# A bidirectional scan in four fused layers: the sum of the two directions' y is moved from VectorE in the output stage to TensorE in the scan

**Trace summary.** One profiled execution on the slowest core, in us unless ns is written; L12 is line 12 of the kernel. 1 busy time (PEld: TensorE's weight loads), 2 busy tenths in 40 slices (PEclk: granted clock), 3 DMA queues, 4 the chain that ended last, 5 costly groups with the idle time before them and its releaser, 6 DMA issues. The chain is left out here.

```text
span 2506.4 us, 31177 instructions; the slowest of 8 cores (2477.7 to 2506.4 us)
## 1 busy us (share of the span) xinstructions
PE 2056.0 (82%) x11878; PEld 1098.2 (44%) x11878; DVE 1779.8 (71%) x1525; ACT 1157.0 (46%) x1874; POOL 1154.4 (46%) x572
## 2 busy tenths in 40 slices
PE   7986368788778888878775749849999999999998
PEld 3332134444444444545443214414333332567776
DVE  1898269999999999999997457761666662134443
ACT  3664356656575757574753020011144546044443
POOL 0242169999999999999996012222200000000000
PEclk9898679999999999999999867875899999589999
DMA  2367973627181617171712956610000000000000
GB/s 62 101 239 235 236 149 95 188 58 198 44 204 43 213 43 206 51 205 51 202 35 55 309 108 105 97 21 0 0 1 1 1 1 1 1 1 7 8 1 13
DMA packets 113763, 224.77 MB, mean 90 GB/s; under 512 B 43744, under 2 KB 48912, under 8 KB 113232
## 3 DMA queue, kind: packets, MB, share of 16 engines
q1 hardware_dynamic: 113616, 222.78, 33.8%
HBM read 151.73 MB, written 71.01 MB: 89 GB/s over the span
## 5 line engine op out<-in xcount | busy, mean ns | idle before, releaser
L714 POOL TENSOR_TENSOR b_hid<-b_hid,b_c_row 128x1024 f32<-128x1024 f32 x240 | 566.2, 2366 | 50.5 <-ACT b_carry L767 29.5
L860 PE MATMUL b_p_op<-b_diag_b,b_dtx_t 128*128 128x128 f32 x3072 | 396.9, 283 | 165.1 <-DVE b_hid L821 156.9
L860 PEld LDWEIGHTS b_p_op<-b_diag_b,b_dtx_t 128*128 128x128 f32 x3072 | 362.1, 194 | 329.3 <-DVE b_hid L821 184.4
L704 POOL TENSOR_TENSOR b_inp<-ahead_room,b_b_row 128x1024 f32<-128x1024 f32 x192 | 454.5, 2367 | 8.9 <-DMA b_b_row<-row_scratch 8.9
L899 PE MATMUL b_p_y<-b_hid,kept_ident 64*64 64x512 f32 x3072 | 373.2, 596 | 7.1 <-POOL b_hid L714 6.2
L821 DVE TENSOR_TENSOR_SCAN b_hid<-b_decay,b_carry,b_p_op 128x1024 f32<-128x1024 f32 x144 | 336.0, 2333 | 2.7 <-PE b_p_op L860 1.5
L821 DVE TENSOR_TENSOR_SCAN b_hid<-b_p_op,b_carry,b_inp 128x1024 f32<-128x1024 f32 x144 | 336.4, 2336 | 0.0
L767 ACT ACTIVATE b_carry<-b_hid 128x1 f32<-128x1 f32 x384 | 76.3, 199 | 336.1 <-DVE b_hid L821 332.4
L1615 DVE TENSOR_REDUCE g_part_max<-g_p_s 128x1 f32<-128x1024 f32 x128 | 155.4, 1221 | 98.2 <-PE g_p_s L1722 97.2
L763 ACT ACTIVATE b_decay<-ahead_room,ahead_a_neg 128x1024 f32<-128x1024 f32 x192 | 217.7, 1134 | 0.0
L763 ACT ACTIVATE b_p_op<-ahead_room,ahead_a_neg 128x1024 f32<-128x1024 f32 x192 | 211.6, 1102 | 0.1
(11 more groups left out here) (215 smaller groups left out, 2995.3 us busy)
## 6 DMA issues: line engine op xcount, KB each, us to landing
b_c_row<-row_scratch SPq DMA_DIRECT2D x80, 512.0 KB, 16.7
b_b_row<-row_scratch SPq DMA_DIRECT2D x64, 512.0 KB, 16.7
xs_scratch<-a_xs SPq DMA_DIRECT2D x16, 768.0 KB, 5.7
dt_scratch<-a_dt SPq DMA_DIRECT2D x16, 768.0 KB, 7.0
dtx_scratch<-a_dtx SPq DMA_DIRECT2D x16, 768.0 KB, 5.8
ahead_room<-dt_scratch SPq DMA_DIRECT2D x24, 512.0 KB, 3.6
ahead_room<-dtx_scratch SPq DMA_DIRECT2D x24, 512.0 KB, 3.6
ahead_room<-xs_scratch SPq DMA_DIRECT2D x24, 512.0 KB, 5.5
```

The source lines that it names most:

```text
L704: pool.tensor_tensor(inp[:, turn % NI, :], dtx[:, g % 2, :], b_row[:, i, :], ALU.mult).then_inc(s["input_pool"], 1)
L714: pool.tensor_tensor(h, h, c_row[:, i, :], ALU.mult).then_inc(s["product_pool"], 1)
L860: mm = pe.matmul(p_op[:, u % NS, block_of(b)], dtx_t[:, g % 2, block_of(b)], diag_b[:, k, block_of(b)], start=True, stop=True)
```

**Starting point.**

- time, median of 3 runs: 2497.54 us (2494.06 to 2499.16)
- the profiled execution: 2508.26 us; span of its slowest core 2506.4 us
- spans of the 8 cores: 2477.7 to 2506.4 us
- PE / DVE / ACT / POOL busy: 82% / 71% / 46% / 46% of the span
- DMA: 224.77 MB, mean 90 GB/s

**Computes.**

```python
x_in = jnp.concatenate([x_norm, x_norm[:, ::-1]], axis=0)      # both directions
out2 = _mamba(x_in, W_in, conv_w, conv_b, W_xproj, W_dt, b_dt, A_log, D, W_out)
out_fwd, out_rev = (out2[:Bb], out2[Bb:, ::-1])
out = (out_fwd + out_rev) * 0.5 + x_flat
# inside _mamba:
def step(h, inp):
    dt_t, B_t, C_t, x_t = inp
    h = jnp.exp(dt_t[:, :, None] * A) * h + (dt_t * x_t)[:, :, None] * B_t[:, None, :]
    y_t = jnp.einsum('ben,bn->be', h, C_t)
    return (h, y_t)
y = ys.transpose(1, 0, 2) + xr * D
y = y * jax.nn.silu(z)                                         # the gate
return y @ W_out
```

**Modification.** In the 12 groups of the reversed direction the forward y of the same positions is loaded into the `xs` buffer once `skip` has read x. Between the states 12 and 13 of the group, `add_forward` adds it into `p_y`, read backwards along the positions, by four identity matmuls. The load of the next group's x then waits for `added` and moves from the start of the group's transfers to behind dtx and dt (and ahead of `load_c`). So the reversed y in DRAM holds the sum. The output stage loads that and the gate, and VectorE makes one pass, gate times y; the gate gets 3 buffers (before 2), y 3 (before 3 forward and 2 reversed).

```diff
--- before.py
+++ after.py
@@ -554,7 +554,7 @@
         s = {k: sem("b_" + k) for k in (
             "a_exp", "a_neg", "made", "ident", "sel", "kept_zeroed", "kept_loaded", "diag_d", "xs", "c1",
             "b_turn", "b_t", "diag_b", "x_turn", "dtx_t", "spread", "decay", "input_pool", "input_pe", "scan",
-            "product_dve", "product_pool", "summed", "skip", "carried", "y_out", "sp_go")}
+            "product_dve", "product_pool", "summed", "skip", "forward", "added", "carried", "y_out", "sp_go")}
         b_loaded = [sem(f"b_row{n}") for n in BY_GPSIMD]
         c_loaded = [sem(f"b_c_row{n}") for n in POOL_STATES]
         own = list(s.values()) + b_loaded + c_loaded + list(ahead.sems.values())
@@ -616,6 +616,19 @@
             c, e = g // EB, g % EB
             return dram[c // NC, c % NC, :, e, :]
 
+        def forward_turn(g):
+
+            return g - GROUPS // SEQ
+
+        def backwards(g):
+
+            return g >= GROUPS // SEQ
+
+        def forward_of(g):
+
+            c, e = g // EB, g % EB
+            return (SEQ * NC - 1 - c) * EB + e
+
         def row(c, r):
 
             src = row_d[c // NC, c % NC, r:r + 1, :]
@@ -633,6 +646,12 @@
 
             def load_x(g):
                 sp.dma_start(xs[:, :], part(xs_d, g)).then_inc(s["xs"], 16)
+
+            def load_forward(g):
+                f = forward_of(g)
+                hold(sp, s["sp_go"], y_stored, (f + 1) * Y_EACH)
+                hold(sp, s["sp_go"], s["skip"], g + 1)
+                sp.dma_start(xs[:, :], part(y_d, f)).then_inc(s["forward"], 16)
 
             def store_y(g):
                 hold(sp, s["sp_go"], s["y_out"], g + 1)
@@ -656,7 +675,9 @@
                 c, e = g // EB, g % EB
                 if g:
                     store_y(g - 1)
-                if g + 1 < GROUPS:
+                if backwards(g):
+                    load_forward(g)
+                elif g + 1 < GROUPS:
                     hold(sp, s["sp_go"], s["skip"], g + 1)
                     load_x(g + 1)
                 if e == 0 and c + 1 < CHUNKS:
@@ -677,6 +698,9 @@
                     sp.dma_start(dtx[:, g % 2, :], part(dtx_d, g + 2)).then_inc(s[f"dtx{g % 2}"], 16)
                     hold(sp, s["sp_go"], s["decay"], (g + 1) * NST)
                     sp.dma_start(dt[:, g % 2, :], part(dt_d, g + 2)).then_inc(s[f"dt{g % 2}"], 16)
+                if backwards(g) and g + 1 < GROUPS:
+                    hold(sp, s["sp_go"], s["added"], forward_turn(g) + 1)
+                    load_x(g + 1)
                 if e == EB - 1 and c + 2 < CHUNKS:
                     hold(sp, s["sp_go"], s["spread"], (c + 1) * EB * len(VECTOR_STATES))
                     ahead.load_c(sp, bc_d, c + 2, s[f"c{c % 2}"])
@@ -891,9 +915,18 @@
                                    xs[half(i), m * TT:(m + 1) * TT], start=True, stop=False)
                 mm.then_inc(s["skip"], 1)
 
+            def add_forward(g):
+                pe.wait_ge(s["forward"], (forward_turn(g) + 1) * 16)
+                for i, j, m in quarters:
+                    mm = pe.matmul(p_y[half(j), i, :], ident[half(i), half(i)],
+                                   xs[half(i), (1 - m) * TT:(2 - m) * TT][:, ::-1], start=False, stop=False)
+                mm.then_inc(s["added"], 1)
+
             def add_state(u):
                 if u % NST == 0:
                     skip(u // NST)
+                if u % NST == NST - 3 and backwards(u // NST):
+                    add_forward(u // NST)
                 wait_product(pe, u)
                 for i, j, m in quarters:
                     mm = pe.matmul(p_y[half(j), i, :], ident[half(i), half(i)],
@@ -942,16 +975,14 @@
         def sb(name, shape, dt=FP32):
             return ctx.enter_context(nc.sbuf_tensor("c_" + name, shape, dt))
 
-        DF, DR, DG, DP, DC = 3, 2, 2, 2, 2
+        DR, DG, DP, DC = 3, 3, 2, 2
         XT = L // 4
-        room = ahead.room[:, 0:(DF + 1) * EB * TT].rearrange("p (i e t) -> p i e t", i=DF + 1, e=EB)
-        yf, gt = room[:, 0:DF], (room[:, DF], sb("gt", [128, EB, TT])[:, :, :])
+        gt = ahead.room[:, 0:DG * EB * TT].rearrange("p (i e t) -> p i e t", i=DG, e=EB)
         yr = sb("yr", [128, DR, EB, TT])
         xc = sb("xc", [128, L])
         p_o = ctx.enter_context(nc.psum_tensor("c_p_o", [128, DP, 2, TT], FP32))
         p_c = ctx.enter_context(nc.psum_tensor("c_p_c", [128, DC, TT], FP32))
-        s = {k: sem("c_" + k) for k in ("x0", "x1", "x2", "x3", "f0", "f1", "f2", "r0", "r1", "g0", "g1", "both", "gated",
-                                        "mm", "out", "mm_c", "conv", "cut0", "cut1", "cut2", "st0", "st1",
+        s = {k: sem("c_" + k) for k in ("x0", "x1", "x2", "x3", "r0", "r1", "r2", "g0", "g1", "g2", "gated", "mm", "out", "mm_c", "conv", "cut0", "cut1", "cut2", "st0", "st1",
                                         "padded", "sp_go", "pool_go")}
         block = ctx.enter_context(nc.Block())
 
@@ -975,15 +1006,12 @@
 
                 j, jr = tile(c), c
                 sp.wait_ge(y_stored, (SEQ * NC if c >= 1 else SEQ * NC - 1) * EB * Y_EACH)
-                freed(sp, s["mm"], c, DF, 2)
-                sp.sem_inc(s["sp_go"], 1)
-                sp.dma_start(yf[:, c % DF, :, :], y_d[0, j // 2, :, :, j % 2 * TT:(j % 2 + 1) * TT]).then_inc(s[f"f{c % DF}"], 16)
-                freed(sp, s["both"], c, DR)
+                freed(sp, s["gated"], c, DR)
                 sp.sem_inc(s["sp_go"], 1)
                 sp.dma_start(yr[:, c % DR, :, :], y_d[1, jr // 2, :, :, jr % 2 * TT:(jr % 2 + 1) * TT]).then_inc(s[f"r{c % DR}"], 16)
-                freed(sp, s["gated"], c, DG)
+                freed(sp, s["mm"], c, DG, 2)
                 sp.sem_inc(s["sp_go"], 1)
-                sp.dma_start(gt[c % DG], gate_d[j, :, :, :]).then_inc(s[f"g{c % DG}"], 16)
+                sp.dma_start(gt[:, c % DG], gate_d[j, :, :, :]).then_inc(s[f"g{c % DG}"], 16)
                 if c * TT % XT == 0:
                     i = j * TT // XT
                     for h in range(2):
@@ -1028,13 +1056,9 @@
             def step(T):
                 c = T
                 if active(c):
-                    i = c % DF
-                    stored(dve, s[f"f{i}"], c + DF, DF, 16)
                     stored(dve, s[f"r{c % DR}"], c + DR, DR, 16)
-                    dve.tensor_tensor(yf[:, i, :, :], yf[:, i, :, :], yr[:, c % DR, :, ::-1], ALU.add).then_inc(s["both"], 1)
-                    reach(dve, s["both"], c, 1, 1)
                     stored(dve, s[f"g{c % DG}"], c + DG, DG, 16)
-                    dve.tensor_tensor(yf[:, i, :, :], yf[:, i, :, :], gt[c % DG], ALU.mult).then_inc(s["gated"], 1)
+                    dve.tensor_tensor(gt[:, c % DG], gt[:, c % DG], yr[:, c % DR, :, ::-1], ALU.mult).then_inc(s["gated"], 1)
                 c = T - 1
                 if active(c):
                     cols = slice(tile(c) * TT, (tile(c) + 1) * TT)
@@ -1059,7 +1083,7 @@
                 freed(pe, s["out"], c, DP, 2)
                 for h in range(2):
                     for e in range(EB):
-                        mm = pe.matmul(p_o[channels(h), c % DP, h, :], kept.w_out[:, e, rows_of(h)], yf[:, c % DF, e, :],
+                        mm = pe.matmul(p_o[channels(h), c % DP, h, :], kept.w_out[:, e, rows_of(h)], gt[:, c % DG, e, :],
                                        start=(e == 0), stop=(e == EB - 1))
                     mm.then_inc(s["mm"], 1)
```

**After the run.** The kernel now needs 0.66% more time.

| | before | after |
|---|---|---|
| time, median | 2497.54 us | 2514.96 us (2509.32 to 2519.52, 5 runs) |
| ratio | | 1.0066, interval 1.0042 to 1.0090 |
| the profiled execution; span of its slowest core | 2508.26; 2506.4 us | 2509.34; 2507.5 us |
| scan, from its second chunk on (start of the first to start of the last odd state's scan there) | 897.3 us on each of the 8 cores (897.2 to 897.4) | 905.7 to 919.3 us, mean 911.6 |
| output stage, last scan to last convolution | mean 102.1 us | mean 84.9 us |

The kernel became slower, by 0.66%. Ratios, and the times of the experiments, are of executions at undisturbed clock. The profiled execution of after is one of the two fastest of its five and that of before is longer than all five timed ones (at most 2502.61 us), so the two spans look more alike than the two medians.

A forecast was written before the change was run, and what follows sets the result against it. VectorE was taken to bound the scan and loads the output stage, with TensorE the limit there afterwards. Terms -10 + 2 + 11 gave about 3 us; stalls discounted to 7 gave -1 to -2: 2496 us, range 2484 to 2509.

The forecast's parts named there:

- The place of the loss: Scan, three chunk ends (groups 14, 17, 20): x load stands behind the row loads; 11 us lost on VectorE.
- a case for the other side: Scan: queue delays x more than estimated, or additions break TensorE's order every group; 2508 us; chance of slower 0.28.
- The cost of each stall: Scan, each of three chunk ends: the input product ends late and VectorE loses 3.6 us.
- the term that TensorE would make up: Scan, between skip product and input product: 3 us of x's 6.6 us delay is made up, 3.6 us lost.
- The discount from 11 to 7 us: Scan: the 11 us of chunk-end stalls were lowered to 7 us because partial overlap was thought likely.
- The additions: Scan: twelve additions of 0.5 us on TensorE mostly fit into idle time; counted as 2 us.
- The output stage: After the scan: a third of y and gate traffic and one VectorE pass go; about 10 us gained (7 + 2.5).
- The start: Output stage: the first tile should start about 2.5 us earlier, after which TensorE becomes the limit.
- more gain if the clock stayed above 0.77: Output stage: more than about 10 us gained if TensorE's granted clock stays above the 0.77 of its last stretch.

The follow-up runs named there:

- a second trace: The changed kernel run once more, differing only in a comment, on the same chip as the kernel before; ratio to it 1.0069 (1.0044 to 1.0093).
- the second pair: The kernel before and the changed kernel, each run once more on one chip with only a comment changed; ratio 1.0069 (1.0044 to 1.0093).

**Why the prediction was wrong.**

The prediction said 2496 us, no clear change, range 2484 to 2509, from a gain of 10 us in the output stage, additions of 2 us, and stalls of 11 us in the scan, discounted to 7. The time was 2515.0 us, slower by 0.66%.

**Main cause: the load of x waits in the queue behind the row loads at three chunk ends, and VectorE, which is busy all the time in the scan, waits with TensorE.** The buffer that x shares with the forward y can be filled only after the addition, at the end of the group, when the 512 KB row loads of the next chunk have filled the queue. On core 2, x landed 16.2, 9.6 and 9.1 us after issue, and VectorE lost 10.95 us at the first of these chunk ends. The scan grew from 897.3 us on every core to 905.7 to 919.3 us (mean 14.3 us more), and in a second trace to 908.4 to 923.8 us. With the addition and the x load moved ahead of the row loads in just the groups that end a chunk, the scan took 897.3 to 897.4 us again on all eight cores and the kernel 2484.4 us, where the changed kernel took 2518.1 us and the kernel before 2501.3 us on the same chip. With the part in the scan alone the kernel was 1.10% slower than before, with the part in the output stage alone 0.87% faster.

The page "DMA: Bandwidth & Descriptors" of the Trainium skill says under "Queues, rings and completion order" that each DMA engine takes the descriptors of one ring in order. The trace agrees: a 512 KB load of x lands in 4.8 us when it is issued ahead of the row loads, and in up to 16.2 us behind them.

Point by point:

- *The place of the loss* was right: the prediction named the x load, the queue of row loads and the three chunk ends, and said that x comes in time inside a chunk. It also named a case for the other side, in which the queue delays x by more than estimated and the kernel takes 2508 us. The kernel did come out slower, but not because x was later than estimated on the mean.
- *The cost of each stall* was the step that failed, in the term that TensorE would make up. The prediction had x 6.6 us late, less 3 us made up, so 3.6 us lost. Over the 24 chunk ends of the eight cores TensorE stood for 4.6 us on the mean (7.8, 3.6 and 2.3 us by chunk end), less than the 6.6 us, and yet the scan lost 4.8 us for each. Each of the 14 waits over 3 us cost VectorE more than its length: 10.15 us cost 10.95 us, and on core 4 a wait of 6.62 us, the delay that was forecast, cost 7.72 us. Of the ten shorter waits eight were made up in part, by 1.0 to 1.5 us. The error lies in the chain from the skip product to the input product. The prediction allowed 1.7 us between their starts, while the trace before has 4.55 us (1112.90 to 1117.45). There the skip product, two additions of a state and one spreading of C keep TensorE busy for 3.5 us, the skip product's 1.03 us and these:

```profile
1113.77 1.03 PE L899 MATMUL b_p_y<-b_hid,kept_ident 64*64 64x512 f32 x8
1115.11 0.41 PE L880 MATMUL b_p_c<-ahead_c_split,b_sel 48*64 48x512 bf16 x4 [0.31 <-DVE b_hid L827]
1115.35 1.03 PE L899 MATMUL b_p_y<-b_hid,kept_ident 64*64 64x512 f32 x8
```

  Behind the wait of 10.15 us the same four steps took 5.1 us, at a granted clock of 0.56; the skip product alone took 1.99 us instead of 1.03. So about 1 us of the 4.55 was slack (an estimate, 4.55 less 3.5), and not 3 us.
- *The discount from 11 to 7 us* had no row behind it. It went the wrong way; the means are 14.3 and 18.2 us in two pairs of traces.
- *The slowest core sets the time.* Before, the scan was equal on all cores to 0.2 us. The stalls differ from core to core (8 to 22 us), and the prediction added a typical core's loss. Where it can be compared this counted for little: in the second comparison of the two kernels, on one chip, the mean over cores and executions rose by 15.9 us (2487.1 to 2503.0) and the mean of the slowest cores by 17.0 us (2500.3 to 2517.3).
- *The additions* were put at 2 us and cost nothing that shows: 588 ns a piece, read backwards, and 897.3 us with all twelve done, four of them earlier in their groups than in the change.
- *The output stage* was put at 10 us and gained 17.2 us (mean of the cores; 18.7 us in the second pair). The start was as forecast and TensorE became the limit as forecast. Its work was put too high: the prediction took the 54.0 us that core 2 needed for the projections, the most of the eight cores, and left them as they were. On the mean they went from 51.7 to 46.7 us, and the idle time ahead of them fell by 11.3 us. The prediction allowed for more gain if the clock stayed above 0.77, but left it out of the sum. That clock was one of core 2: in the last 18 us before TensorE had no gap there and 0.81, while six of the eight cores had 0.99 to 1.00 at the same place.
- *The window stage* was not in the sum at all. On the mean of the cores it took 269.8 and 271.2 us in two traces of the kernel before, 278.1 and 283.8 us in two of the changed kernel, and 281.2 us with the part in the scan alone. So 8 to 13 us are lost there, and the changed output stage is not needed for it. In it stores that the change does not touch take longer, 9.5 to 16.4 us on the eight cores instead of 7.7 to 12.9. Why is open. The stalls of the scan may have a part in it, as the stage took 273.9 us with the late load mended (but 267.6 to 286.8 over the cores). It does not follow their size: with the forward y added before state 4 in every group the scan was longer and more uneven than that of the change (903.5 to 932.8 us), and the window stage took only 274.2 us. That cores out of step disturb one another's stores is not shown, and this last figure speaks against it.

So the sum for a mean core was -17 us in the output stage, +14 in the scan and +8 in the window stage, and -19, +18 and +13 in the second pair of traces. The gain that was sought was there in full, and was more than lost in the wait for a few loads and in the longer window stage.

**What to carry to other kernels.**

When a load is moved later, read what stands ahead of it in its queue at the worst point of the loop, and take the range of its landings over the cores. Then count, from the rows, all that the waiting engine has to do between the late load and what the bottleneck needs; here nothing of a long wait was made up, and the lower clock behind it came on top. Where two fills share one buffer, both have to be kept ahead of the burst: mending one moved the wait to the other, and only the timeline showed that it was another wait.

**What the runs showed of the hardware.**

- A wait of 10.15 us took TensorE's granted clock from 1.00 down towards the lower level; the 5 us behind it ran at 0.56, and after that it was 1.00 again. The page "TensorE: Matmul & The Clock Gate" of the Trainium skill (What's actually happening) gives an idle level of 1.2 GHz and a busy one of 2.4 GHz, and the trace agrees for this wait. In the output stage of core 0 a stretch of 20 us had TensorE busy for 10.96 us at 0.67 before and for 19.21 us at 0.91 after. A full stretch is no warrant of 1.00, though: cores 2 and 3 had 0.81 in the last 18 us of that stage before, with TensorE busy for all of it.
- Quarter matmuls of 64x512 read backwards took 588 ns, those read forwards 589 ns at the median in the trace before.
- Stores of 364.5 KB in packets under 512 bytes had medians of 7.7 to 12.9 us over the cores in one kernel and of 9.5 to 16.4 us in another that issues them alike, on one chip.
- A 512 KB load landed in 4.8 us ahead of the 18 row loads of 512 KB and in 7.8 to 16.2 us behind them, over the cores and chunk ends.
